# Selective scan: both channel halves in one scan and one product, except in every fourth unit

## What was changed

In three units of four, one scan of 1024 columns over both halves takes the place of two of 512, and one product of 1024 columns that of two. The PSUM tiles of pA and pH become one tile of two banks each. The scan waits for both exponentials and for the product of the unit that used pH before, and counts both halves when it ends; the product waits for the whole scan. In every fourth unit (product on GpSimd) both scans stay as they were. The decay at the first column of the second half is 0 like that of every sequence, so the state isn't carried from one half to the other.

```diff
-        pA, pH, pY, pR = ([st.ps(f"{n}{c}", [P, 512]) for c in range(NC)] for n in ("pA", "pH", "pY", "pR"))
+        pA2, pH2 = st.ps("pA", [P, NC, 512]), st.ps("pH", [P, NC, 512])
+        pA, pH = [pA2[:, c] for c in range(NC)], [pH2[:, c] for c in range(NC)]
+        pY, pR = ([st.ps(f"{n}{c}", [P, 512]) for c in range(NC)] for n in ("pY", "pR"))
...
                 def scans(u):
                     done(dve, dbu_made, u)
-                    for c in range(NC):
-                        done(dve, da_made, 2 * u + c)
-                        if on_pool(u):
-                            product_done(dve, u - 4)
-                            h = hh[:, c, :]
-                        else:
-                            product_done(dve, u - 2 if on_pool(u - 1) else u - 1)
-                            h = pH[c][:, :]
-                        dve.tensor_tensor_scan(h, pA[c][:, :], dbu[:, u % 3, c, :], 0.0, ALU.mult, ALU.add
-                                               ).then_inc(h_made, 1)
+                    if on_pool(u):
+                        product_done(dve, u - 4)
+                        for c in range(NC):
+                            done(dve, da_made, 2 * u + c)
+                            dve.tensor_tensor_scan(hh[:, c, :], pA[c], dbu[:, u % 3, c, :], 0.0, ALU.mult, ALU.add
+                                                   ).then_inc(h_made, 1)
+                        return
+
+                    done(dve, da_made, 2 * u + 1)
+                    product_done(dve, u - 2 if on_pool(u - 1) else u - 1)
+                    both = lambda ap: ap.rearrange("p c t -> p (c t)")
+                    dve.tensor_tensor_scan(both(pH2[:, :, :]), both(pA2[:, :, :]), both(dbu[:, u % 3]), 0.0, ALU.mult,
+                                           ALU.add).then_inc(h_made, 2)
 
                 def products(u):
                     done(dve, y_added, u - 3)
-                    for c in range(NC):
-                        done(dve, h_made, 2 * u + c)
-                        dve.tensor_tensor(hc[:, u % 3, c, :], pH[c][:, :], BC[:, u % RING, 1, :], ALU.mult
-                                          ).then_inc(hc_dve, 1)
+                    done(dve, h_made, 2 * u + 1)
+                    dve.tensor_tensor(hc[:, u % 3], pH2[:, :, :], bc(BC[:, u % RING, 1, :], 1, NC), ALU.mult
+                                      ).then_inc(hc_dve, 2)
```

## What the kernel has to compute

```python
def _selective_scan(xc, delta, A, Bm, Cm):
    dA = jnp.exp(delta[..., None] * A)
    dBx = delta[..., None] * Bm[:, :, None, :] * xc[..., None]
    h0 = jnp.zeros((xc.shape[0], xc.shape[2], A.shape[1]), xc.dtype)

    def step(h, inp):
        dA_t, dBx_t, c_t = inp
        h = dA_t * h + dBx_t
        y = jnp.einsum('bdn,bn->bd', h, c_t)
        return (h, y)
    _, ys = jax.lax.scan(step, h0, (dA.swapaxes(0, 1), dBx.swapaxes(0, 1), Cm.swapaxes(0, 1)))
    return ys.swapaxes(0, 1)
```

## Baseline

| | us |
|---|---|
| time before, median of 3 (lowest, highest) | 4183.98 (4183.06, 4191.82) |
| the profiled execution's own time | 4188.06 |
| its span | 4185.8 |
| selective scan, first scan to last product | 2657.4 to 3138.4 |
| busy in the stretch 2655 to 3140: PE, DVE, ACT, POOL | 390.0, 437.7, 246.5, 405.3 |

### Its profile

The page is one execution under the profiler, slowest core; times in us unless marked ns, Lnnn a source line. Parts: engine busy times, 40 slices in busy tenths (PEclk is TensorE's granted clock), DMA queues, the critical chain, the costliest instruction groups (busy, mean ns, idle before and its releaser), DMA issues. The chain is left out here.

```text
span 4185.8 us, 86810 instructions
## 1 busy us (share of the span) xinstructions
PE 3283.4 (78%) x26671; PEld 2326.8 (56%) x26671; DVE 2539.9 (61%) x6083; ACT 2143.5 (51%) x6425; POOL 1714.2 (41%) x1532
## 2 busy tenths in 40 slices
PE   6969477889999597765899998688873457967956
PEld 4759324667777486544677776233322335734644
DVE  6956573557777475243577777598894321435862
ACT  5545316867777464312566665454541124646954
POOL 3620100025665595043355553688880340205730
PEclk9989689999999798876899998899995677977979
DMA  3300002222222000111111110444332125900000
GB/s 93 91 14 0 6 7 62 80 61 68 68 65 68 27 1 6 51 32 42 30 29 30 29 30 18 132 142 136 133 116 82 21 44 148 241 13 5 2 6 20
DMA packets 138682, 235.41 MB, mean 56 GB/s; under 512 B 27868, under 2 KB 99455, under 8 KB 137704
## 3 DMA queue, kind: packets, MB, share of 16 engines
q1 hardware_dynamic: 130344, 223.45, 18.0%
q0 software_dynamic: 8128, 9.45, 1.3%
HBM read 202.28 MB, written 13.71 MB: 52 GB/s over the span
## 5 line engine op out<-in xcount | busy, mean ns | idle before, releaser
L2336 POOL TENSOR_TENSOR l2x_att_prob<-l2x_att_prob,l2x_att_rs 128x1028 f32<-128x1028 f32 x128 | 243.1, 1899 | 277.4 <-DVE l2x_att_rs L2521 277.4
L3032 PE MATMUL l2a_pY<-l2a_hc,ident 128*128 128x512 f32 x512 | 273.4, 673 | 91.1 <-POOL l2a_hc L2949 56.9
L2480 ACT ACTIVATE l2x_att_prob<-l2x_att_pS,l2x_att_nmx 128x257 f32<-128x257 f32 x512 | 236.0, 473 | 210.1 <-DVE l2x_att_nmx L2516 210.1
L2336 POOL TENSOR_TENSOR l1x_att_prob<-l1x_att_prob,l1x_att_rs 128x1028 f32<-128x1028 f32 x128 | 243.2, 1900 | 206.5 <-DVE l1x_att_rs L2521 206.5
L2480 ACT ACTIVATE l1x_att_prob<-l1x_att_pS,l1x_att_nmx 128x257 f32<-128x257 f32 x512 | 236.0, 474 | 147.9 <-DVE l1x_att_nmx L2516 147.8
L2919 POOL TENSOR_TENSOR l2a_dbu<-l2a_dx,l2a_BC 128x1024 f32<-128x1024 f32 x128 | 298.5, 2353 | 21.0 <-PE l2a_pY L3032 10.7
L3049 ACT ACTIVATE l2a_pA<-l2a_dl,l2a_A 128x512 f32<-128x512 f32 x256 | 174.5, 690 | 187.7 <-DVE l2a_pH L3155 112.5
L2532 DVE COPY l1x_att_probT<-l1x_att_pT 86x512 f32<-86x512 f32 x256 | 175.6, 686 | 114.9 <-PE l1x_att_pT L2422 107.4
L3032 PEld LDWEIGHTS l2a_pY<-l2a_hc,ident 128*128 128x128 f32 x512 | 103.5, 211 | 252.6 <-issue 119.5
L2532 DVE COPY l2x_att_probT<-l2x_att_pT 86x512 f32<-86x512 f32 x256 | 175.9, 687 | 108.9 <-PE l2x_att_pT L2422 108.9
L3155 DVE TENSOR_TENSOR_SCAN l2a_pH<-l2a_pA,l2a_dbu 128x512 f32<-128x512 f32 x192 | 224.8, 1216 | 23.3 <-POOL l2a_dbu L2919 12.2
(11 more groups left out here) (724 smaller groups left out, 9287.1 us busy)
## 6 DMA issues: line engine op xcount, KB each, us to landing
l2a_BC<-l2a_rows SPq DMA_DIRECT2D x128, 512.0 KB, 3.8
l3x_att_ctn<-ctx_n SPq DMA_DIRECT2D x32, 576.0 KB, 11.0
l0x_att_kvs<-ctx_t SPq DMA_DIRECT2D x32, 514.0 KB, 3.5
l1x_k_xin<-ctx_t SPq DMA_DIRECT2D x32, 514.0 KB, 3.5
l1x_att_ctx<-ctx_t SPq DMA_DIRECT2D x128, 128.5 KB, 2.1
l1x_att_kT<-l1x_KA SPq DMA_DIRECT2D x128, 128.5 KB, 2.2
l2x_att_ctx<-ctx_t SPq DMA_DIRECT2D x128, 128.5 KB, 2.1
l3x_att_ctx<-ctx_t SPq DMA_DIRECT2D x32, 514.0 KB, 8.6
```

The source lines that it names most:

```text
L2336: pool.tensor_tensor(p, p, bc(rs[:, b, :], 2, KEYS), ALU.mult).then_inc(scaled, 1)
L2480: last = act.activation(prob[:, b, j, 0:KEYS], pS[:, j, 0:KEYS], ACT.Exp, bias=nmx[:, b, j:j + 1], accum_out=sums[:, b, j:j + 1])
L3032: last = pe.matmul(pY[c][:, :], env.ident[:, :], hc[:, u % 3, c, :], start=False, stop=n == NS - 1)
```

## Forecast, written ahead of the run

VectorE was taken to set the pace of the scan stage. The new order, joined instruction times included, adds 46 us and small operations give back 16: plus 30 us, 4214 us, range 4196 to 4234.

## Timing with the edit

Run time went up by 0.51%.

| | before | with the change |
|---|---|---|
| kernel, median (lowest, highest), us | 4183.98 (4178.24, 4191.82) | 4207.06 (4197.51, 4215.86) |
| ratio to before, 95% interval | | 1.0051 (1.003 to 1.0072) |
| span of the profiled execution, us | 4185.8 | 4195.3 |
| first scan to end of last product, us | 481.7 | 511.5 |

The kernel became 23 us slower. The profiled executions show only 9.5 us between them, because the stages around the scan, whose code is the same, scatter from one execution to the next: all that lies outside the scan stage took between 3684 and 3709 us in the eight executions profiled in this study, 3696 us on average.

A forecast was written before the change was run, and what follows sets the result against it.

The forecast's parts named there:

- What bounds the stage: Selective scan, about 483 us: VectorE sets the pace, idle 23.3 us ahead of scans; ScalarE's exponentials wait 187.7 us.
- What the joining saves: Scans and products in 96 of 128 units: joined scan 2.28 us, product 1.21 us, saving 13 us in all.
- The ordinary unit: Two units of four: both exponentials follow the scan, 3.88 us from scan to scan, 0.23 us more each.
- VectorE's own chain from scan to scan: Joined scan, then product, on VectorE: 3.73 us against 3.65 measured before; 0.08 us in the sum per four units.
- The unit after a product on GpSimd: The joined scan there waits for both exponentials with nothing else on VectorE: 0.9 us new idle time per four units.
- small operations: About three of VectorE's seven per 16 units, 0.67 us each, fall into the new gaps and give back 16 us.
- The sum: Scan stage's net effect on the kernel: 46 us added, 16 us given back, plus 30 us.
- The way to the other side: Scan stage: gaps filled altogether, 13 us saving remains, 4171 us; chance of faster by over 0.2% was 0.06.

## Review

### Why the prediction was right, and where a term was off

A unit below is one of the 128 rounds of exponentials, scans and products, 16 to a group; an ordinary one has its product on VectorE and no small operation beside it. In one of four the product is made on GpSimd.

The main cause of the 23 us is the order of the work. With the joined scan and its whole waits, both exponentials and the product start only after the scan of both halves, and the next scan only after both exponentials. Before, the first exponential ran beside the second scan, and the product began before the scans had ended. Shown by the kernel before with only its waits made whole, and all its scans and products left at 512 columns: its scan stage grew from 481.7 to 507.5 us, where the change has 511.5 us, and the kernel's time came to 1.0039 times that of before, where the change has 1.0051. The later product isn't enough for it: with the product joined and the scans left narrow, the stage took 484.9 us.

- **What bounds the stage.** Forecast: VectorE, with ScalarE's exponentials waiting for it. Right for the kernel before. With the change VectorE's busy time stayed the same (437.65 and 438.45 us) and its idle time rose by 29 us; the idle time ahead of the scans that ended with an exponential rose from 4.6 to 43.3 us, and that ahead of the products from 0.0 to 12.2 us.
- **What the joining saves.** Forecast: 13 us, since the neighbours overlap already. Right in kind, too large. The joined scan takes 2298 ns and the product 1224 ns (forecast 2280 and 1210), and the busy time of the two groups fell from 346.5 to 338.1 us, by 8.4 us. No gain from it shows in the time: the kernel with whole waits and narrow instructions is no slower than the change. Another 512 columns add 2298 - 1216 = 1082 ns to a scan and 1224 - 675 = 549 ns to a product. The Trainium skill's page "DVE: opcode table, instruction layouts, handler registers and perf-mode slots", section 6, says that the built-in scan runs at half throughput, and the trace agrees. By the numbers of the trace all but 134 of a narrow scan's 1216 ns go with its columns, and so there is little to save by joining two.
- **The ordinary unit.** Forecast: 3.88 us instead of 3.65, since both exponentials follow the scan. Measured 3.89 us. The mechanism is right, but two of its terms were off and cancelled: the two exponentials overlap and took 1.30 us, not 1.38, and the joined scan began 0.20 us after them, not 0.11. VectorE's own chain from scan to scan, forecast at 3.73 us, comes to 2.30 + 0.13 + 1.23 + 0.13 = 3.79 us from the change's own rows, and was 3.78 us where a second tile had taken the exponentials off its way. So of the 0.24 us that the unit lost, some 0.14 us are the later product on VectorE and 0.10 us the exponentials.
- **The unit after a product on GpSimd.** Forecast: 0.9 us of new idle time, four times per group, of which small operations give back about half: net 1.6 us per group. Measured 3.25 us instead of 2.25 where nothing fills the gap, so the mechanism is right and the 0.9 us nearly so; but over the four units of a group the net is 0.43 - 0.27 + 1.00 - 0.23 = 0.93 us. This is the mis-sized term: in two of the four units VectorE had waited before as well (0.89 us for an operation of ScalarE, 1.15 us for GpSimd, in one group), and those waits were absorbed.
- **Two terms that the forecast didn't have**, of nearly equal size and opposite sign. ScalarE switches its table to Ln and back once per group, and a scan that needs both of the exponentials behind the second load idles 1.61 us instead of 0.66: that unit grew by 1.08 us, 0.84 us more than an ordinary one. And at the group's border, where VectorE waits for TensorE's last sum, the unit became 0.77 us shorter, since what runs late there waits less.
- **The sum.** Forecast plus 30 us, measured plus 29.8 us in the stage and plus 23 us in the median of the kernel. That the stage agrees so closely is partly luck. A middle group grew by 3.27 us, where the forecast comes to 3.75, and the first and the last group grew by 4.7 and 4.9 us. The rest of the kernel scatters by 25 us between executions.
- **The way to the other side** (the gaps filled altogether, 4171 us) didn't happen. What was filled came to 10.6 us, ahead of two small operations (the convolution's result and the gate), against 40.4 us of new idle time ahead of scans and products.
- **Was one wait enough?** No. With the exponentials held back until both scans were done, and nothing else changed, the stage took 482.5 us; with the scans held back until both exponentials were done, 492.4 us; with the product joined, and so held back until both scans were done, 484.9 us. Alone they add 0.8, 10.7 and 3.2 us, all three waits together 25.8. Their costs in the middle of a group nearly add up (0.76, 1.78 and 0.98 us, against 3.73 together), but the wait at the group's border, which gives back 0.70, 0.99 and 0.92 us of them when each stands alone, gives back only 0.79 us of all.
- **Whose wait ends last.** In the kernel with whole waits and narrow instructions an ordinary unit took 3.87 us, but its exponentials were 0.04 us short of setting that; VectorE's own later products did. Only 13.9 us of its idle time ended with an exponential. So it shows that the order costs the time, and not that the exponentials hold back every unit of it.
- **TensorE as a rival.** Its granted clock in the stage fell from 0.91 to 0.88 with the change, but VectorE's wait for its sums fell as well, from 20.4 to 15.7 us. So nothing points to it, though no run held the clock fixed.

What stays open: what the joined scan would be worth with two tiles for the exponentials in turn and its result in PSUM. With the result in SBUF the second tile made the stage 16.1 us shorter (557.1 to 541.0 us), but both of these were slower than the change (511.5 us), since the product with both inputs in SBUF took 2006 and 2138 ns on average instead of 1224.

### What to carry to other kernels

Before two instructions are joined, look at what waits for the first of them and what the first waits for. If two engines hand halves to one another, the halves are the pipeline, and joining them on one side saves only the fixed cost that doesn't overlap yet (here 8.4 us of instruction time, with no gain in the stage), while both engines' work on the whole adds up in the loop. It pays to test such a cause by making only the waits coarser and keeping the instructions, for that takes three changed lines. Then look in that trace too at which wait ends last, and don't take a wait that costs nothing alone for harmless: several may be hidden by the same slack.

### What the runs showed of the hardware that I had not expected

- A product of VectorE with both inputs in SBUF, beside a GpSimd that works on SBUF most of the time, took 2006 ns on average (1224 at the least, 3193 at the most), against 1224 ns with one input in PSUM; GpSimd's own multiplication rose from 2355 to 2968 ns. As some of these products still took 1224 ns, the place of the inputs alone isn't what costs the time. The Trainium skill's "GPSIMD Engine Reference", section 8, names contention of the two engines for VectorE instructions with two SBUF inputs, and the trace agrees: the scan, with one input in PSUM and its output in SBUF, stayed at 2290 ns.
- A joined scan that waited for an exponential began 0.20 us after its end, a narrow one 0.09 us after it; after a product on VectorE both began 0.13 us later. The reason isn't shown.
- Loading another function's table takes ScalarE 1283 ns, and in the trace of the kernel before no other time shows beside it: the exponentials ran until 2878.59, the load started at 2878.61 and the first Ln at 2879.91. The page "ScalarE: Activation LUTs" of the Trainium skill, section "What ACT_TABLE_LOAD costs", gives about 1283 ns for a load and about 1380 ns for a drain with it, 2.66 us per switch. The load agrees; for the whole the measurement decides, 1.28 us per switch.
